# Normalisation by groups inside the stages, reordered projections, and a gated feed-forward whose second matrix runs between the halves of the next block's first

## The diff under test

- Statistics no longer have stages of their own. Inside each stage they are computed for a group of tiles (4 in the mixture of experts and the delta projections, 8 in the projections, all as x arrives at the start), and the next group's are put between other work. The loads of weights run inside the stages.
- `project_qkv`: the loop over batches is written out, the rows of the next batch are made between the splits of this one. For `l1_ffn` the root mean square is derived from the variance, so both norms are one scaling; the normalised rows are also kept. The root mean squares for the feed-forward are computed in `project_out` behind each addition.
- The projection with convolution is a function of its own: gain times cosine and gain times sine are tables made once, ScalarE does the first tap, the copies out of PSUM and two of the four steps of the split, which is spread over neighbours in the order.
- The gated feed-forward: first matrix's first half of block k, transposes of k+1, second matrix of k-1, logits of k+1, first matrix's second half of k; two buffers for h, separate PSUM for transposes.
- `topk_heads`: 8 heads in the loop's body. The clearing of the sorted rows in DRAM moves from the first mixture of experts to the holographic stage.

```diff
-def layernorm_statistics(core, name, loads=()):
...
-            for t in range(NT):
-                nc.vector.bn_stats(parts[:, t, :], core.x[:, t, :])
...
-def rms_statistics(core, name, xn, rinv, loads=()):
...
+def rows_statistics(core, dve, tiles):
+
+    nc = core.nc
+    for t in tiles:
+        nc.vector.bn_stats(core.parts[:, t, :], core.x[:, t, :])
+    dve.drain()
+    for t in tiles:
+        last = nc.vector.bn_aggr(core.mean_var[:, t, :], core.parts[:, t, :])
+    return last
...
+        def _(dve):
+            nc.vector.memset(core.ln_eps[:], LN_EPS)
+            for b in range(B):
+                dve.wait_ge(x_loaded[b], 16)
+                last = rows_statistics(core, dve, range(b * TB, (b + 1) * TB))
+            last.then_inc(var_full, 1)
+            dve.wait_ge(std_full, 1)
+            nc.vector.reciprocal(core.rstd[:], core.std[:])
...
+            def statistics(k):
+                rows_statistics(core, dve, range(k * BT, (k + 1) * BT)).then_inc(var_full, 1)
+
+            statistics(0)
+            statistics(1)
+            for k in range(NB):
+                dve.wait_ge(std_full, k + 1)
+                nc.vector.reciprocal(core.rstd[:, k * BT:(k + 1) * BT], core.std[:, k * BT:(k + 1) * BT])
+                dve.drain()
+                for t in range(k * BT, (k + 1) * BT):
+                    nc.vector.tensor_scalar(xn[:, t, :], core.x[:, t, :], core.mean_var[:, t, 0:1], core.rstd[:, t:t + 1],
+                                            ALU.subtract, ALU.mult).then_inc(row_full, 1)
+                if k + 2 < NB:
+                    statistics(k + 2)
 
...
+            def layer_rows(b):
...
+                if b:
+                    dve.wait_ge(tr_full, b * HT)
+                scale = core.rstd if normed is None else both
+                for t in range(b * TB, (b + 1) * TB):
+                    nc.vector.tensor_scalar(xrow[:, t % TB, :], core.x[:, t, :], core.mean_var[:, t, 0:1], scale[:, t:t + 1],
+                                            ALU.subtract, ALU.mult).then_inc(row_full, 1)
+
+            def keep_rows(b):
+                if normed is not None:
+                    for t in range(b * TB, (b + 1) * TB):
+                        nc.vector.tensor_scalar(normed[:, t, :], core.x[:, t, :], core.mean_var[:, t, 0:1],
+                                                core.rstd[:, t:t + 1], ALU.subtract, ALU.mult)
...
+            statistics(0)
+            inverses(0)
+            layer_rows(0)
+            statistics(1)
+            for b in range(B):
+                keep_rows(b)
+                split(b, 0)
+                if b + 1 < B:
+                    inverses(b + 1)
+                split(b, 1)
+                if b + 1 < B:
+                    layer_rows(b + 1)
+                split(b, 2)
+                if b + 2 < B:
+                    statistics(b + 2)
+                split(b, 3)
+
+
...
+            def first_tap(b, i):
+                if b and i < 2:
+                    act.wait_ge(sc_full, b * N)
+                if b and i == 2:
+                    act.wait_ge(val_full, b * HT)
+                nc.scalar.activation(conv[:, i], xt[:, :, 0:S], ACT.Identity, scale=taps[:, i, 0:1]).then_inc(tap_full, 1)
...
+            def first(b, n):
+                act.wait_ge(whole, b * N + n + 1)
+                if b:
+                    act.wait_ge(part_out[n], b * 48)
+                nc.scalar.activation(part[:, n, 0, :], turned[:, (b * N + n) % 3, :], ACT.Copy).then_inc(first_out, 1)
+
+            def second(b, n):
+                act.wait_ge(less, b * N + n + 1)
+                nc.scalar.activation(part[:, n, 1, :], left[:, n % 2, :], ACT.Copy).then_inc(second_out, 1)
...
+            def by_cosine(b, n):
+                c, which = cw(n)
+                dve.wait_ge(raw_full, b * N + n + 1)
+                nc.vector.tensor_tensor(turned[:, (b * N + n) % 3, :], raw[:, n % 2, :], gain[:, c, :],
+                                        ALU.mult).then_inc(raw_used, 1)
+
+            def by_sine(b, n):
+                c, which = cw(n)
+                to = turned[:, (b * N + n) % 3, :]
+                dve.drain()
+                dve.wait_ge(sw_full, DC + b * N + n + 1)
+                nc.vector.tensor_tensor(rest[:], sw[:], gain_sin[:, c, :], ALU.mult).then_inc(sw_free, 1)
+                dve.drain()
+                nc.vector.tensor_tensor(to, to, rest[:], ALU.add).then_inc(whole, 1)
+
+            def without_first(b, n):
+                dve.wait_ge(first_out, b * N + n + 1)
+                nc.vector.tensor_tensor(left[:, n % 2, :], turned[:, (b * N + n) % 3, :], part[:, n, 0, :],
+                                        ALU.subtract).then_inc(less, 1)
+
+            def third(b, n):
+                dve.wait_ge(second_out, b * N + n + 1)
+                nc.vector.tensor_tensor(part[:, n, 2, :], left[:, n % 2, :], part[:, n, 1, :],
+                                        ALU.subtract).then_inc(third_out, 1)
...
+            statistics(1)
+            for b in range(B):
+                convolve(b, 0)
+                if b:
+                    third(b - 1, 3)
+                convolve(b, 1)
+                convolve(b, 2)
+                by_cosine(b, 0)
+                by_cosine(b, 1)
+                by_sine(b, 0)
+                by_cosine(b, 2)
+                if b + 1 < B:
+                    layer_rows(b + 1)
+                by_sine(b, 1)
+                without_first(b, 0)
+                by_cosine(b, 3)
+                by_sine(b, 2)
+                without_first(b, 1)
+                third(b, 0)
+                by_sine(b, 3)
+                without_first(b, 2)
+                third(b, 1)
+                dve.drain()
+                without_first(b, 3)
+                third(b, 2)
+                if b + 2 < B:
+                    statistics(b + 2)
+            third(B - 1, 3)
 
...
+                    if rinv is not None:
+                        dve.drain()
+                        for t in (2 * i, 2 * i + 1):
+                            nc.vector.tensor_tensor_reduce(
+                                out=junk[:, t % 2, :], in0=target[:, t, :], in1=target[:, t, :], scale=1.0, scalar=0.0,
+                                op0=ALU.mult, op1=ALU.add, accum_out=squares[:, t:t + 1])
+            if rinv is not None:
+                nc.vector.memset(eps[:], RMS_EPS)
+                dve.drain().then_inc(squares_full, 1)
+                dve.wait_ge(root_full, 1)
+                nc.vector.reciprocal(rinv[:], root[:])
...
-    LEAD, UNROLL, TOTAL, LOOPED = 4, 4, HEADS + 4, HEADS - 4
+    LEAD, UNROLL, TOTAL, LOOPED = 4, 8, HEADS + 4, HEADS - 4
...
+            def down(k):
+                pe.wait_ge(h_full, (k + 1) * EC)
+                for i in range(PAIRS):
+                    if k:
+                        pe.wait_ge(dn_used, (k - 1) * PAIRS + i + 1)
+                    for t in (2 * i, 2 * i + 1):
+                        for m in range(EC):
+                            last = nc.tensor.matmul(dn[:, i, (t % 2) * D:(t % 2 + 1) * D], h[:, k % 2, m, t * P:(t + 1) * P],
+                                                    down_w[:, m, :], start=(m == 0), stop=(m == EC - 1))
                     last.then_inc(dn_full, 1)
 
...
+            transposes(0)
+            logits(0)
+            pe.wait_ge(up_in, 16)
+            for k in range(NB):
+                up_half(k, 0)
+                if k + 1 < NB:
+                    transposes(k + 1)
+                if k:
+                    if k == 1:
+                        pe.wait_ge(down_in, 16)
+                    down(k - 1)
+                if k + 1 < NB:
+                    logits(k + 1)
+                up_half(k, 1)
+            down(NB - 1)
 
...
             rows(0)
+            rows(1)
             shift(0)
             gates(0)
-            blocks(dve, emit)
-
-
+            for k in range(NB):
+                if k + 2 < NB:
+                    rows(k + 2)
+                if k:
+                    down(k - 1)
+                if k + 1 < NB:
+                    shift(k + 1)
+                    gates(k + 1)
+            down(NB - 1)
```

More of the change, by code:

```diff
@@ L261, in holographic @@
         loads.append((dft[:], dft_dram.rearrange("a p n -> p a n")))
-        statistics(loads)
+        load(loads)
         block = st.block()
@@ L268, in slot, with _ @@
             return ps[:, i, :, :].rearrange("p a n -> p (a n)")
+        @block.sync
+        def _(sp):
+            sp.wait_ge(zero_full, 1)
+            clear = sorted_dram[0].rearrange("(j p) d -> p j d", p=P)
+            slots = clear.shape[1]
+            for j in range(0, slots, slots // 4):
+                sp.dma_start(clear[:, j:j + slots // 4, :],
+                             zero[:].rearrange("p (j d) -> p j d", j=1).to_broadcast([P, slots // 4, D])).then_inc(cleared, 16)
+            sp.wait_ge(cleared, 16 * 4)
         @block.gpsimd
         def _(pool):
+            nc.gpsimd.memset(zero[:], 0.0).then_inc(zero_full, 1)
```

(141 more changed lines are left out.)

855 lines of the change are left out of this document (483 added, 372 removed).

## The computation

```python
x = x + holographic(layernorm(x))        # per-head FFT, cumulative sum
x = x + moe(layernorm(x))                # shared + top-2 of 8 experts, sigmoid router
x = x + delta_memory(layernorm(x))       # recurrence over 8x8 blocks
x = x + moe(layernorm(x))
x = x + attention(layernorm(x))          # 16 heads of 16, bias
x = x + l1_ffn(layernorm(x))
x = x + topk_attention(layernorm(x))     # see below
x = x + l1_ffn(layernorm(x))

def l1_ffn(y):
    y = y + causal_attention(rmsnorm(y) * n1_w)
    z = rmsnorm(y) * n2_w
    gp = softmax(z @ gate_w.T)
    ew = top_k(gp, 2); ew = ew / (sum(ew) + 1e-9)
    return y + (silu(z @ up_w.T) @ down_w.T) * sum(ew)

def topk_attention(y):
    q, k, v = split(y @ qkv_w.T)
    q, k, v = (sum(tap[i] * shift(t, 3 - i) for i in range(4)) for t in (q, k, v))
    q, k = rope(q * gain), rope(k * gain)   # gain = 0.5 + 0.3 cos(..) + 0.2 cos(..)
    # causal scores, the 102 largest of a row kept, softmax, times v, projection
```

## Baseline

| | before |
|---|---|
| median of three runs | 7048.38 us |
| the profiled execution: its own time | 7045.16 us |
| its span | 7043.3 us |
| PE / DVE / ACT / POOL busy | 75% / 64% / 50% / 24% of the span |
| mean granted TensorE clock | 0.848 of full speed |

### One profiled run, no edit

How to read it: one execution, slowest core, us unless ns; L and a number is a source line. 1 busy time by engine, 2 the same in 40 slices (tenths; PEclk the granted TensorE clock), 3 DMA queues, 4 the chain that set the end, 5 groups by cost and what they waited for, 6 DMA issues and landing times. The chain is left out here.

```text
span 7043.3 us, 119970 instructions
## 1 busy us (share of the span) xinstructions
PE 5284.9 (75%) x33440; PEld 3013.1 (43%) x33505; DVE 4499.3 (64%) x10239; ACT 3556.8 (50%) x6865; POOL 1685.2 (24%) x5169
## 2 busy tenths in 40 slices
PE   7896677967997689969554676666666764799878
PEld 4683565833443334436331333333333332344355
DVE  5334784355775677731586888888888875577531
ACT  2132221212664246632104999999999980266522
POOL 0303003030000000000003667666666660000000
PEclk9898887987998889979776777877878777799989
DMA  1331002324444254420021111111111102544310
GB/s 33 135 113 47 0 0 77 114 93 120 77 70 83 103 94 73 73 69 0 11 83 58 32 34 34 31 35 33 32 35 32 33 24 72 142 70 73 75 32 24
DMA packets 322193, 417.62 MB, mean 59 GB/s; under 512 B 61665, under 2 KB 208994, under 8 KB 321570
## 3 DMA queue, kind: packets, MB, share of 16 engines
q1 hardware_dynamic: 309282, 377.45, 22.6%
q0 software_dynamic: 12288, 33.57, 1.5%
HBM read 257.57 MB, written 152.04 MB: 58 GB/s over the span
## 5 line engine op out<-in xcount | busy, mean ns | idle before, releaser
L2204 ACT ACTIVATE attn_b_heads_signs<-attn_b_heads_scores,attn_b_heads_at_now 128x256 bf16<-128x256 f32 (+6 forms) x1792 | 1463.9, 818 | 68.1 <-POOLq L2345 32.5
L1736 ACT ACTIVATE ffn_heads_pt<-ffn_heads_sct 128x1024 f32<-128x1024 f32 (+3 forms) x768 | 588.7, 810 | 364.2 <-PE ffn_heads_sct L1667 280.4
L1789 DVE TENSOR_REDUCE ffn_heads_nmax<-ffn_heads_sc 128x1 f32<-128x512 f32 (+1 forms) x896 | 586.2, 688 | 162.5 <-PE ffn_heads_sc L1641 93.0
L2096 PE MATMUL attn_b_heads_sc<-attn_b_heads_ka,attn_b_heads_qa 96*128 96x512 bf16 (+3 forms) x768 | 319.1, 498 | 469.2 <-DVE attn_b_heads_scores L2383 371.8
L1638 PE MATMUL ffn_heads_sc<-ffn_heads_ks,ffn_heads_qs 96*128 96x512 bf16 (+3 forms) x1536 | 486.5, 346 | 71.7 <-DMA ffn_heads_v<-v_rows 57.8
L2438 DVE MAX8 attn_b_heads_below<-attn_b_heads_sc 128x8 f32<-128x256 f32 (+6 forms) x448 | 371.4, 833 | 119.5 <-issue 83.6
L2383 DVE TENSOR_SCALAR_CACHE_REDUCE attn_b_heads_scores<-attn_b_heads_sc 128x128 f32<-128x128 f32 (+7 forms) x512 | 373.3, 757 | 87.4 <-PE attn_b_heads_sc L2099 72.2
L1663 PE MATMUL ffn_heads_sct<-ffn_heads_qs,ffn_heads_ks 99*128 99x512 bf16 (+3 forms) x1536 | 411.9, 331 | 12.7 <-ACT ffn_heads_pt L1736 11.9
L2415 DVE TENSOR_SCALAR_CACHE_REDUCE attn_b_heads_above<-attn_b_heads_scores,attn_b_heads_below 128x256 bf16<-128x256 f32 (+6 forms) x448 | 363.2, 873 | 41.6 <-POOL attn_b_heads_below L2322 41.6
L1736 ACT ACTIVATE attn_a_heads_pt<-attn_a_heads_sct 128x1024 f32<-128x1024 f32 (+3 forms) x384 | 297.3, 812 | 175.6 <-PE attn_a_heads_sct L1667 135.8
L2222 ACT ACTIVATE attn_b_heads_pt<-attn_b_heads_sct 128x512 f32<-128x512 f32 x576 | 334.7, 591 | 88.6 <-PE attn_b_heads_sct L2150 87.5
(11 more groups left out here) (438 smaller groups left out, 12331.0 us busy)
## 6 DMA issues: line engine op xcount, KB each, us to landing
qk<-ffn_qkv_part SPq DMA_DIRECT2D x96, 256.0 KB, 2.2
ffn_heads_qs<-qk SPq DMA_DIRECT2D x192, 128.0 KB, 4.4
ffn_heads_ks<-qk SPq DMA_DIRECT2D x192, 128.0 KB, 7.0
ffn_xs<-rows_sorted SPq DMA_DIRECT2D x36, 512.0 KB, 4.2
products_sorted<-ffn_y SPq DMA_DIRECT2D x36, 512.0 KB, 3.2
v_rows<-ffn_qkv_vt SPq DMA_DIRECT2D x8, 2048.0 KB, 8.0
ffn_heads_v<-v_rows SPq DMA_DIRECT2D x32, 512.0 KB, 8.9
qk<-attn_a_qkv_part SPq DMA_DIRECT2D x48, 256.0 KB, 2.1
```

Source lines behind the costliest of these rows:

```text
L1736: nc.scalar.activation(pt[:, j % PT, 2 * p:2 * p + 2, 0:nb * P], sct[:, p, :, 0:nb * P], ACT.Exp).then_inc(pt_full, 1)
L1789: last = nc.vector.tensor_reduce(flat[:, first:second + 1:step], sc[:, bank, 0:len(fill) * w].rearrange("p (n k) -> p n k", k=w), AX.X, AL ...
L2096: last = nc.tensor.matmul(sc[:, n % 2, lo:hi], q[:, t * P:(t + 1) * P], k[:, lo:hi], start=True, stop=not has and not more)
L2204: last = nc.scalar.activation(signs[:, OFF[t] - P:OFF[t + 1] - P], scores[:, h % 4, OFF[t]:OFF[t + 1]], ACT.Sign, bias=at_now[:, h % 4, 0, ...
```

## Timing with the edit

Faster: a run takes 4.3% less time than it did.

| | before | after |
|---|---|---|
| median | 7045.74 us (7041.60 to 7049.34) | 6741.95 us (6729.72 to 6744.04) |
| runs | 4 | 4 |
| profiled execution: own time, span | 7045.16 us, 7043.3 us | 6740.86 us, 6739.0 us |
| mean granted TensorE clock | 0.848 | 0.864 |

The median before is that of four runs; the 7048.38 us given above was that of three of them. The ratio is 0.9565, with an interval of 0.9549 to 0.9582: 4.3% faster. No stage got longer by more than 5 us.

The account below looks back on a forecast made before the run. The prediction took the limit to differ by stage: TensorE's stand-stills between stages, VectorE in the projections, TensorE's waits in the feed-forward. Savings of 175 + 40 + 50 + 35 + 16 = 316 us gave 6732, predicted as 6735 us, range 6660 to 6815.

Parts of the forecast that it names:

- stand-stills: Between stages TensorE waits while VectorE computes statistics; leaving only the first group of tiles there saves about 175 us together.
- The gated feed-forward: TensorE's waits for copied columns and the logits' reader are filled: some 2.2 us a block, 35 us in 16 blocks.
- The projection with convolution: VectorE, busy nearly throughout, loses operations and gains statistics: about 57 us a batch for 70.4, 50 us in all.
- The plain projections: With the next rows ready, a batch takes 28 us for 31.7; three stages of four batches save about 40 us.
- The unrolled loops: Unrolled loops in the top-k heads and the delta projections give perhaps 16 us, as ScalarE is busy most of the time.
- The strongest way to slower: Top-k heads' doubled body makes engines fetch instructions on the path: about 7065 us; chance of over 0.2% slower 0.02.

## Afterwards

### Why the forecast of 6735 us held, and which of its terms did not

**The main cause is that TensorE no longer stands still ahead of the stages.** Before, VectorE worked through the statistics of all 32 tiles (in `l1_ffn` also the rows and the root mean squares) between two stages: 19.5 us ahead of a mixture, 44 us ahead of the causal attention, with no matmul in them. After, 4.0 and 5.8 us are left, and the other groups are done while TensorE works on earlier ones. With the normalisation put back into stages of its own, and everything else of the change kept, the kernel took 6893.68 us in place of 6741.95: 151.7 of the 304 us gained hang on this alone. The forecast priced these stretches one by one at 175 us, 8 of them at the start. The two traces give 173.2 us, and 9.1 us at the start, 7 us more than forecast. Gross and net differ here, and the forecast gave the moved work no price outside the projection with convolution: with the stages put back, the stand-stills grew by 173.8 us, and the stages that had held the statistics (the projections of `l1_ffn`, the one with convolution, the delta stage) got 31.4 us shorter. So the idle time removed was worth 142 to 152 us; the upper figure counts 12 us by which the top-k heads and the plain attention's projection took longer in that run without more work to do.

**The gated feed-forward: mechanism right, size wrong (35 forecast, 58.4 measured).** The forecast counted two waits of TensorE a block, for the copied columns and for the logits' reader, and set 2.2 us a block for them. The trace of before has waits of 1.66 and 0.55 us, so the sum was exact (the 1.57 us that it read is the length of ScalarE's copies, not the wait itself). But a block went from 34.5 to 30.2 us, by 4.3. The step that failed is that the matmuls after the wait were taken to keep their speed: the second matrix took 15.77 us with the wait ahead of it and takes 13.98 without. The trace shows the granted clock at 0.73 and then at the 1.2 GHz level (0.50) in its first 4 us before the change; after it, all second matrices take 13.98 to 14.08 us. With the old order put back alone, a wait of 1.36 us came back in each block, the slow second matrix in 8 of 14 blocks, and the kernel took 31.4 us more. So half of the 58 us is the order, shown by that run. Where the other half lay can be read from the traces: before the change the waits of a block were 0.85 us longer than in that run (12 us in 14 blocks), and the second matrix was slow in all 14 blocks and not in 8 (another 12 us). Whether separate PSUM, the second buffer or straight-line code removed them, no run tells.

The Trainium skill's page "TensorE: Matmul & The Clock Gate", section "A second HAM failure mode: psum-queue depth-cycling", says of a bf16 kernel that frequent small idle times between groups of matmuls make the clock go back and forth between its two levels, and that this degrades the throughput. The trace with the old order agrees, in float32: 1.36 us of idle time, then a busy second matrix with 2 us at a clock of 0.50 between stretches of 0.80 and 0.85, and 15.75 us in place of 14.06. From before to after the change the mean clock of the stage rose from 0.93 to 0.97, and both matrices have one speed now.

**The projection with convolution: direction right, size wrong (50 forecast, 23.3 measured beside its 9.8 us of stand-still).** The forecast counted VectorE's operations that went, and put a batch at 57 us in place of 70.4; it took 63.5. (Four times 6.9 us are 27.6; 4.3 of them were lost again outside the steady batches.) Two steps failed. The smaller one is the sum: the operations named come to 14.3 us a batch, and the statistics that moved in cost 3.3 us, which gives 59.5 and not 57. The trace has VectorE busy 63.6 us in a batch before and 52.0 after, 11.6 us less where 13.4 were forecast. The larger one is to take the engine that had been busy nearly all the time as the only limit after its work was cut: VectorE's idle time in a batch rose from 6.8 to 11.5 us. Once ScalarE had taken over copies, a tap and two steps of the split, VectorE waited 34.4 us in this stage for ScalarE's copies of the channel groups, up to 8.6 us at a time for the last group's, because three engines work through fixed orders and that copy stood behind the next batch's columns. With that group moved ahead of them the kernel took 6723.39 us, 18.6 less, and a batch 59.3 us; 19.3 us of waits remained, 11.2 of them now for TensorE. "Perfetto Trace Analysis" of the Trainium skill, section "Tensor Engine Instruction (MATMUL, LD_WEIGHTS)", states that ScalarE and VectorE take their instructions strictly in order. The trace agrees: VectorE stood up to 8.6 us at the operation that needs the late copy and ran none of those behind it.

**The plain projections: near (40 forecast, 33.4 measured, statistics included).** VectorE's waits for ScalarE's copies fell from 42.8 to 16.0 us in the first `l1_ffn`'s projection, as foreseen in kind, but a batch took 30.2 us, not 28. The forecast had no term for the statistics and kept rows that moved in: with them taken out again that projection took 137.6 us in place of 143.7 (148.3 before the change). ScalarE waited 26.8 us in a stage for the store of the values, of which there was one buffer. With two buffers that wait was gone and the batch took 27.2 us in the stages of `l1_ffn`, yet the kernel as a whole took 6737.59 us, within the scatter of 6741.95. So that wait explains the 2 us a batch, and removing it is not shown to be worth anything to the whole.

**The unrolled loops: no gain seen (16 forecast).** The top-k heads took 2131.8 us for 2127.4, and the delta projections, now with statistics in them, 114.5 for 113.8. Four variants of the changed kernel, all with the doubled body, took 2124 to 2140 us for the top-k heads, so a difference of 4 us can't be told from scatter, and no run had the changed kernel with the short body. ScalarE is busy 1878 of 2132 us in the heads, and a longer loop body doesn't shorten its work. The strongest way to slower, that the doubled body would make engines wait for instructions on the path, did not come.

The total, 6742 against 6735, is better than its terms, and that is luck. The stand-stills gave 7 us more than forecast, the feed-forward 23 more, the convolution 27 less, the plain projections 7 less, the loops 16 less, and all other stages 7 us that no term had. The term that carried over half of the sum was right, and the other errors cancelled. The 7 us in the other stages are not explained. Their largest part, 9.7 us in the heads and output projection of the first `l1_ffn`, is more than the 5 us by which that stage differs among the changed kernel and its four variants; the 4.2 us in the second are less than its 6 us.

### What to carry to other kernels

A stretch in which the matmul engine has zero instructions, between two stages, is the safest gain to price: its length is in the profile, and all but the first group's share comes back, less what the same work costs inside (of 174 us some 30 here). When a wait stands ahead of a long run of matmuls, look at the granted clock behind it: the wait's own length may be little more than half of its cost (here 19 of 33 us). When work is taken from the busiest engine, don't price the stage by what that engine has left; follow one batch through the orders of all engines and look for the item that now comes last.

### What the runs showed of the hardware that was not expected

- A TensorE wait of 1.36 us, with 8 transposes (1.04 us) ahead of it and 16 matmuls of 8 columns (1.92 us) behind it, was followed by a drop of the clock from 1.00 to 0.50 in the second matrix in 8 of 14 blocks. In the other 6 the same sequence was followed by a fast one (14.06 in place of 15.75 us). With the same small matmuls and no wait no second matrix was slow (13.98 to 14.08 us in all 16 blocks of the changed kernel). What decides between the 8 and the 6 is open.
- The drop does not lie at the wait. The clock is 1.00 in the 1.78 us of logits right behind it, and 0.50 between 2 and 4 us after the second matrix's start, in the middle of dense work.
